# A two-layer decoder on one core: its two sequences put one stage apart in a single job list

**Profile.** One profiled execution on the slowest core, in us unless ns is written; L12 is line 12 of the kernel. 1 busy time (PEld: TensorE's weight loads), 2 busy tenths in 40 slices (PEclk: granted clock), 3 DMA queues, 4 the chain that ended last, 5 costly groups with the idle time before them and its releaser, 6 DMA issues.

```text
span 469.8 us, 6364 instructions
## 1 busy us (share of the span) xinstructions
PE 377.7 (80%) x2210; PEld 186.0 (40%) x2210; DVE 299.5 (64%) x688; ACT 201.7 (43%) x381; POOL 120.7 (26%) x105
## 2 busy tenths in 40 slices
PE   3888878789988697988888844288999999999535
PEld 2333324245455342333435500143444455456414
DVE  4677834657724646767743899547777876763575
ACT  2255562355462621455343721023555466555141
POOL 8000000045663000000000124100546545568022
PEclk9899997999999766799797875568999999999956
DMA  7832200003000200320200000000032312300000
GB/s 219 212 73 64 54 16 0 22 2 80 12 2 2 89 0 0 77 60 2 67 3 1 2 1 0 0 0 23 13 80 67 79 27 66 80 0 1 1 1 22
DMA packets 18127, 17.85 MB, mean 38 GB/s; under 512 B 5424, under 2 KB 12336, under 8 KB 18096
## 3 DMA queue, kind: packets, MB, share of 16 engines
q1 hardware_dynamic: 18096, 17.45, 15.3%
HBM read 6.11 MB, written 0.26 MB: 14 GB/s over the span
## 4 chain that ended last, share of the span: by engine, by line
PE 62%; DVE 27%; ACT 5%; issue 4%; DMA 1%; POOL 1%; SPq 0%; DVEq 0%; POOLq 0%
PE ACC L650 10%; PE PS L621 9%; PE PS L530 6%; DVE mx L1131 6%; PE PS L542 4%; PE PS L525 4%; DVE mx L1133 3%; PE PS L514 3%; PE ACC L668 3%; PE PS L527 2%; PE PS L586 2%; DVE V L1370 2%; PE PS L734 2%; PE ACC L643 2%; PE PS L539 2%
## 5 line engine op out<-in xcount | busy, mean ns | idle before, releaser
L965 ACT ACTIVATE Pr<-PS 128x512 f32<-128x512 f32 x160 | 90.8, 590 | 63.3 <-PE PS L621 34.8
L477 POOL TENSOR_TENSOR Psum<-Pr 128x512 f32<-128x512 f32 x24 | 31.1, 1297 | 136.7 <-ACT Pr L965 136.2
L1133 DVE TENSOR_REDUCE mx<-PS 128x1 f32<-128x512 f32 x96 | 60.0, 681 | 7.7 <-PE PS L542 7.6
L621 PE MATMUL PS<-Q,K 128*128 128x256 f16 x384 | 56.4, 275 | 2.2 <-issue 1.3
L650 PE MATMUL ACC<-Pr,V 128*64 128x256 f32 x384 | 55.9, 396 | 0.0
L621 PEld LDWEIGHTS PS<-Q,K 128*128 128x128 f16 x384 | 34.9, 98 | 26.6 <-issue 16.7
L1131 DVE TENSOR_REDUCE mx<-PS 128x2 f32<-128x512 f32 x64 | 39.7, 683 | 2.3 <-PE PS L539 2.0
L479 POOL TENSOR_TENSOR Psum<-Psum,Pr 128x512 f32<-128x512 f32 x24 | 30.4, 1267 | 39.3 <-ACT Pr L965 39.3
L1197 DVE TENSOR_TENSOR Zs<-ACC,Zs 128x256 f32<-128x256 f32 x24 | 10.2, 425 | 44.6 <-ACT Zs L981 44.6
L542 PE MATMUL PS<-K,Q 128*128 128x512 f16 x96 | 35.0, 386 | 4.0 <-DVE mx L1133 2.0
L530 PE MATMUL PS<-wv_c,ctxT 96*128 96x512 f32 x48 | 33.5, 847 | 1.5 <-issue 0.9
(11 more groups left out here) (250 smaller groups left out, 589.6 us busy)
## 6 DMA issues: line engine op xcount, KB each, us to landing
K<-Kh SPq DMA_DIRECT2D x48, 128.0 KB, 2.3
K<-Kl SPq DMA_DIRECT2D x24, 128.0 KB, 2.4
Q<-Ql SPq DMA_DIRECT2D x24, 64.0 KB, 2.0
Q<-mrow SPq DMA_DIRECT2D x44, 1.0 KB, 1.7
wq_c<-in_c_Wq_dram SPq DMA_DIRECT2D x1, 512.0 KB, 9.2
wo_c<-in_c_Wo_dram SPq DMA_DIRECT2D x1, 512.0 KB, 9.4
Pr<-in_ctx_dram SPq DMA_DIRECT2D x1, 384.0 KB, 3.6
wk_c<-in_c_Wk_dram SPq DMA_DIRECT2D x1, 384.0 KB, 6.8
```

The source lines that it names most:

```text
L477: alone(nc.gpsimd.tensor_tensor(t, p[:, 0, :], p[:, 1, :], ALU.add), "sums_done")
L621: last = mm(dst[:, h * S:(h + 1) * S], K_[:, u % 3, h, keys], Q_[:, u % 3, h, b * S:(b + 1) * S], start=(first == 0), stop=(first == 1))
L965: A(Pr[:, n % 3, half * 512:(half + 1) * 512], SC3[:, m % 3, :], ACT.Exp, scale=ph.scale).then_inc(sem("exp_done"), 1)
L1133: last = v.tensor_reduce(mx[:, u % 2, t, i % 2:i % 2 + 1], src, AX, ALU.max)
```

**Timings so far.**

| | us |
|---|---|
| median of 3 runs (lowest to highest) | 466.44 (465.77 to 470.6) |
| span of the profiled execution | 469.8 |
| TensorE busy in it | 377.7 (80%) |
| VectorE busy | 299.5 (64%) |
| ScalarE busy | 201.7 (43%) |
| GpSimd busy | 120.7 (26%) |

**Reference program.**

```python
x = x + attn0(ln(x))          # A: 16 heads of 8, softmax over 256 tokens, plus ln(x) itself
x = x + cross0(ln(x), ctx)    # X: 8 heads of 64, softmax over 512 context tokens
x = x + mixer(ln(x))          # F: 16 heads of 8; tokens are put in two classes by a similarity
                              #    scaled with its min and max over BOTH sequences; keys of the
                              #    other class are masked; the first 5 tokens get both classes
x = x + delta(ln(x))          # D: state = state*(1 - b*k*k) + b*v*k, step by step over tokens
x = x + cross1(ln(x), ctx)    # Y: 16 heads of 64, softmax over 512 context tokens
x = x + ffn(ln(x))            # E: 128 -> 512, gelu, layernorm, 512 -> 128, ternary weights
```

**Change tried.** The program is written anew. `plan()` makes one list of jobs; all five engines walk that list and do their part of each job. A unit is now four or two heads of ONE sequence, with two chunks; sequence 1 runs one stage behind sequence 0 (A0 A1 X0 X1 F0 F1 Y0 Y1), so that the end of a stage of one sequence, its layer norm, and the delta rule stand among the chunks of the other. A unit's maxima are turned in its predecessor's second and last chunk. All projections from x and the context are three fp16 products (high x high, high x low, low x high) in place of one fp32 product. The wide queries' high halves are put in place by DMA and no longer by VectorE copies; a head of a unit now takes its own set of placing DMAs per sequence. The square roots are Ln and Exp with a Newton step, so no other activation table than that of gelu is loaded. The class rows of the mixer go in by DMA and no longer as matmuls.

```diff
-        self.U = heads // self.hu
...
-                jobs = [mx(u + 1, 0, 4), mx(u + 1, 4, 8),
-                        one("turn", u + 1, 2) + one("q", u + 2) + one("k", u + 2), []][c]
...
-                jobs = [mx(u + 1, 0, 1) + (one("k", u + 2, 1) if u >= 1 else []) + mx(u + 1, 1, 4),
-                        mx(u + 1, 4, 8), one("turn", u + 1, 2) + one("q", u + 2), one("k", u + 3)][c]
...
+COUNT = {"A": 4, "X": 4, "F": 4, "Y": 8}
+UNITS = [(p, b, u) for p in "AXFY" for b in range(B) for u in range(COUNT[p])]
...
+    def chunk(self, a, k, aux):
+
+        parts = [("sc", a, (k, 0)), ("sc", a, (k, 1))] + self.open
+        aux = list(aux)
+        if self.ended is not None:
+            aux.insert(min(2, len(aux)), ("den" if a_wide(self.ended) else "zt", self.ended, 0))
+            self.ended = None
+        while parts or aux:
+            self.jobs += parts[:1] + aux[:1]
+            parts, aux = parts[1:], aux[1:]
+        self.close()
+        self.open = [("pv", a, (k, 0)), ("pv", a, (k, 1))]
...
+            if k == 0:
+                jobs = (prep(a + 2) if left >= 2 else []) + (mx(a + 1, 2) if left >= 1 else [])
+            else:
+                jobs = (turn(a + 1) if left >= 1 else []) + (key(a + 3) if left >= 3 and p in "XY" else []) + \
+                    (mx(a + 2, 0, 2) if left >= 2 else [])
+            o.chunk(a, k, between.get(r, [])[:1] + jobs[:2] + between.get(r, [])[1:] + jobs[2:] + extra.get(r, []))
...
+    zt = o.flush()
+    o.add(*step(0, 1), zt, ("rm", 1, 0), *step(0, 2, *key(Y0)), *step(0, 3, ("zT", 2, 1)), *step(0, 4, ("out", 2, 1)), ("ln1", 3, 1),
+          *step(0, 5, *key(Y0 + 1)), ("ln2", 3, 1), *step(0, 6, ("xT", 3, 1)), *step(0, 7, *key(Y0 + 2)), ("dp", 1, 0),
+          ("do", 0, 0), ("dv1", 0, 0), ("dp", 1, 1), ("dv2", 0, 0), ("dp", 1, 2), ("dy", 0, 0), ("dn", 1, 0), ("dw", 0, 0), *norm(4, 0),
+          ("dt", 1, 0), ("xT", 4, 0), *prep(Y0), ("dt", 1, 1), *prep(Y0 + 1), ("res", 4, 0), *step(1, 0), *mx(Y0), *turn(Y0),
+          *step(1, 1, *mx(Y0 + 1, 0, 2)), *step(1, 2))
...
+            def rows(a):
+
+                p, b, u = UNITS[a]
+                consumed(sp, "turn", a, 0)
+                for j in range(2 if a_wide(a) else 4):
+                    dst = Q12[64 - 64 * j:65 - 64 * j, w_at[a] % 3, 2 + j, :] if a_wide(a) else \
+                        Qr[MAXROW:MAXROW + 1, b, u % 3, j, :]
+                    sp.dma_start(dst, mrow[j:j + 1, a % 2, :]).then_inc(sem(f"rows{a % 2}"), 16)
...
+                    for dst, src in ((K1[own, r, h, :], Kh[own, e, :]), (K1[other, r, h, :], Kh[own, e, :]),
+                                     (K2[own, r, h, :], Kl[own, e, :])):
+                        sp.dma_start(dst, src).then_inc(sem(f"placed_k{e}"), 16)
...
+                for h in range(2):
+                    own, other = slice(64 * h, 64 * h + 64), slice(64 - 64 * h, P - 64 * h)
+                    sp.dma_start(Q12[own, r, h:h + 3:2, :], Qh[own, e, :].unsqueeze(1).to_broadcast([64, 2, S]))\
+                        .then_inc(sem(f"placed_q{e}"), 16)
+                    sp.dma_start(Q12[other, r, h, :], Ql[own, e, :]).then_inc(sem(f"placed_q{e}"), 16)
...
+            def three(dst, left, right, start=True, stop=True):
+
+                (lh, ll), (rh, rl) = left, right
+                mm(dst, lh, rh, start=start, stop=False)
+                mm(dst, lh, rl, start=False, stop=False)
+                return mm(dst, ll, rh, start=False, stop=stop)
...
+            def inverse_root(dst, between, src, n):
+
+                A(between, src, ACT.Ln).then_inc(sem("act_ln"), 1)
+                act.wait_ge(sem("act_ln"), n)
+                return A(dst, between, ACT.Exp, scale=-0.5)
...
-                            for h in range(2):
-                                own = slice(64 * h, 64 * h + 64)
-                                for Q_ in (Q1, Q2):
-                                    last = v.tensor_copy(Q_[own, u % 3, h, :], high[own, :])
```

More of the change, by code:

```diff
@@ L57, in constants @@
     c[:, C_ID:C_ID + P] = np.eye(P)
[L58 to L64, removed]
+    c[:, C_NQ] = -1.0 * (p // 32 == 1)
+    c[:, C_NK] = -1.0 * (p // 32 == 2)
     half = np.zeros((P, NCH), np.float16)
@@ L67, in constants @@
         half[:, R_SEL + j * P:R_SEL + (j + 1) * P] = p[:, None] == (p[None, :] // 8) * 8 + j
-    half[0, R_POS:R_POS + P] = row == 25
-    half[0, R_NEG:R_NEG + P] = row == 26
+    for j in range(4):
+        half[0:96, R_BLK + j * S:R_BLK + (j + 1) * S] = ((p[0:96] % 32) // 8 == j)[:, None]
+    half[NEGROW, R_QX:R_QX + 16 * REG] = 1.0
     return c, half
[L73 to L85, removed]
-        self.U = heads // self.hu
[L87 to L119, removed]
-                jobs = [mx(u + 1, 0, 4), mx(u + 1, 4, 8),
-                        one("turn", u + 1, 2) + one("q", u + 2) + one("k", u + 2), []][c]
[L122 to L131, removed]
-                jobs = [mx(u + 1, 0, 1) + (one("k", u + 2, 1) if u >= 1 else []) + mx(u + 1, 1, 4),
-                        mx(u + 1, 4, 8), one("turn", u + 1, 2) + one("q", u + 2), one("k", u + 3)][c]
[L134 to L144, removed]
@@ new lines @@
+COUNT = {"A": 4, "X": 4, "F": 4, "Y": 8}
+UNITS = [(p, b, u) for p in "AXFY" for b in range(B) for u in range(COUNT[p])]
+AT = {unit: a for a, unit in enumerate(UNITS)}
+SCALE = {"A": 8 ** -0.5, "F": 8 ** -0.5, "X": 64 ** -0.5, "Y": 64 ** -0.5}
+SMALL = [a for a, (p, b, u) in enumerate(UNITS) if p in "AF"]
+WIDE = [a for a, (p, b, u) in enumerate(UNITS) if p in "XY"]
+NORM = {"A": 0, "X": 1, "F": 2, "Y": 4}
+BANKED = ("cT", "kq", "k", "q", "v", "v8", "max", "turn", "zT", "out", "xT", "cq", "cs", "rs", "rt", "rv", "rz",
+          "dp", "dt", "dj", "do", "dy", "dw", "tg", "tt", "eh", "et", "eo")
@@ new lines, with __init__, add, close @@
+class Order:
+    def __init__(self):
+        self.jobs, self.open, self.ended = [], [], None
+    def add(self, *jobs):
+        self.jobs += jobs
+    def chunk(self, a, k, aux):
[9 more added lines that the diff above has]
+        self.open = [("pv", a, (k, 0)), ("pv", a, (k, 1))]
+    def close(self):
+        if self.open and self.open[1][2] == (1, 1):
+            self.ended = self.open[0][1]
+            if not a_wide(self.ended):
+                self.jobs.append(("zc", self.ended, 0))
+        self.open = []
+    def flush(self):
+        self.jobs += self.open
+        self.close()
+        a, self.ended = self.ended, None
+        return ("den" if a_wide(a) else "zt", a, 0)
@@ L147, with nth @@
+ORDER = plan()
+BANK = {job: n for n, job in enumerate(job for job in ORDER if job[0] in BANKED)}
+def nth(*kinds):
+    return {job: n + 1 for n, job in enumerate(job for job in ORDER if job[0] in kinds)}
 INPUTS = {
@@ L212, in decoder @@
[L212 to L220, removed]
@@ new lines, in decoder @@
+        for i, n in enumerate(("d_Wk", "d_Wq", "d_Wv", "d_Wg")):
+            raw[n] = late[:, 3072 + i * D:3072 + (i + 1) * D]
+        raw["d_Wbeta"] = late[:, 3584:3584 + H16]
+        old = wx["X"][:].bitcast(F32).rearrange("p a b c -> p (a b c)")
+        wfc, wpj, lnw1 = (old[:, i * 512:(i + 1) * 512] for i in range(3))
+        small = wr["A"][:].rearrange("p a u r c -> p (a u r c)")
+        lnb1 = small[:, 0:1024].bitcast(F32)
+        fcT, pjT = small[:, 1024:1536], small[:, 1536:2048]
@@ new lines, in decoder, with consumed, free @@
+        n_exp = nth("sc")
+        n_mask = nth("kq")
+        n_high = {job: i + 1 for i, job in enumerate(j for j in ORDER if j[0] in ("kq", "k", "q"))}
+        n_norm = nth("ln1", "dv1", "ev1")
+        n_xn = nth("ln2")
+        w_at = {a: i for i, a in enumerate(WIDE)}
+        s_at = {a: i for i, a in enumerate(SMALL)}
+        def consumed(engine, *job):
+            engine.wait_ge(sem(f"aux_free{BANK[job] % 3}"), BANK[job] // 3 + 1)
+        def free(ins, job):
+            ins.then_inc(sem(f"aux_free{BANK[job] % 3}"), 1)
@@ new lines, in bank, with placed, rows_sent, chunk @@
+        def bank(job):
+            return AUX[:, BANK[job] % 3, :]
+        def placed(engine, kind, a):
+            i = w_at[a]
+            engine.wait_ge(sem(f"placed_{kind}{i % 2}"), (i // 2 + 1) * 16 * (6 if kind == "k" else 4))
+        def rows_sent(engine, a):
+            same = [y for y in range(a + 1) if y % 2 == a % 2]
+            engine.wait_ge(sem(f"rows{a % 2}"), 16 * sum(2 if a_wide(y) else 4 for y in same))
+        def chunk(a, k):
+            return 2 * a + k
+        def tokens(b):
+            return slice(b * S, (b + 1) * S)
@@ new lines, in sums @@
+            def sums(a, k):
+                c = chunk(a, k)
+                i = w_at[a]
+                if i >= 2 and k == 0:
+                    pool.wait_ge(sem("den_ready"), WIDE[i - 2] + 1)
+                pool.wait_ge(sem("exp_done"), n_exp["sc", a, (k, 1)])
+                e = Pr[:, c % 3, :].rearrange("p (k hq) -> p k hq", k=2)
+                t = Psum[:, i % 2, :]
+                if k == 0:
```

(113 more changed lines are left out.)

1827 lines of the change are left out of this document (832 added, 995 removed).

**Estimate beforehand.** Taken as bounds: TensorE in most of Y, VectorE in A and F, with time lost between stages. Sum: 466 - 106 (gaps) + 45 (small units) + 20 (wide units) + 5 (delta steps) = 430 us, range 390 to 470.

**Effect.** The kernel now needs 42.9% more time.

| | before | after |
|---|---|---|
| median, us (lowest to highest) | 467.1 (465.77 to 470.6) | 667.25 (664.99 to 668.81) |
| span of the profiled execution, us | 469.8 | 666.3 |
| mean granted TensorE clock in it | 0.873 | 0.753 |

The new kernel is slower: 1.429 times the time before, 95% interval 1.422 to 1.435, or 200 us more. 430 us was forecast, with 390 to 470 as the range. Where several executions were timed, those in the chip's faster state are compared; one of the four of experiment 5 (594.39 us) wasn't in it and is left out.

A forecast was written before the change was run, and what follows sets the result against it.

The forecast's parts named there:

- VectorE for the pacer: Stages A and F of the kernel before: VectorE was taken to set their pace, while TensorE bounds most of Y.
- Gaps, 106 us saved (24 + 35 + 32 + 15): Stretches A to X, X to F, F to Y, after Y: the other sequence's chunks fill most of them, 106 us saved.
- Small units, 45 us lost: Stages A and F: sixteen half-size units, 9.1 us each against about 6 before, lose about 45 us with the first stage's start.
- The chain of 9.1 us: Small unit: projection, q/k split, four maxima, turn, copy, four row issues and landing take 9.1 us in all.
- Wide units, 20 us lost: Stages X and Y: 24 units lose about 20 us, fewer keys made ahead included.
- 5 us for the delta steps: Stage Y: delta steps standing among its chunks give back some 5 us of the saving.
- Units of 7.5 us: Wide unit: 12 issues on one queue take 7.1 us, the rows' chain 7.5 us, against 7.2 us each before.
- TensorE's cheaper projections: Projections on TensorE get cheaper, but that pays only where TensorE ends last; no size in the sum.
- The strongest other side, 490 us: Rows' chain and queue add up, engines wait for others' latencies at boundaries: 490 us; slower by over 1% had chance 0.15.
- Its first half: In the 490 us case: rows' chain and queue add up, so each of 40 units waits another 1.5 us.

The follow-up runs named there:

- experiment 5: Wide units' queries made half a unit earlier, against the new kernel with the joint Ln and Exp table loaded at the start: 585.82 us, 1.257 times before.

**Why the prediction was wrong.**

The kernel got slower, 467.1 to 667.25 us, 1.429 times (1.422 to 1.435), where 430 us was forecast. All of the loss lies inside the four attention stages, which grew from 231.7 to 484.6 us: 149.8 us of that is idle time of TensorE, 65.7 us is its busy time that left the gaps between the stages, and 37 us is busy time that came on top. Between the stages 56.0 us were saved. Three parts make up the 200 us: surplus table loads (68.5 us) and dependent jobs too close to each other (52 us), both shown by taking them away, and what is left (80 us): an overlap that wins next to nothing while the stages wait more, which is read from the traces and tried in one place only.

1. **Activation tables, 68.5 us.** The old program loaded the joint table of Ln and Exp by name in four places; the new one kept only the place after gelu, near its end. It now loads a table 86 times, at 1.28 us, where the old one did 7 times: up to that place each layer norm and each denominator of a wide unit loads one table for Ln and another for Exp. With one line added that loads the joint table by name at the start of ScalarE's program, the kernel took 598.7 us. With its four lines taken out, the old kernel took 509.85 us (one execution), 42.4 us more than with them. The forecast said nothing of tables: of the lines that the diff took away it looked only at those that compute. Loads count as busy time of ScalarE, which rose from 201.7 to 320.6 us.

2. **Dependent jobs too close in the list, 52 us.** Each engine walks the same list in order, so a consumer that stands next to its producer makes its whole engine wait, with everything behind it. In the kernel with the table line, TensorE waited 32.4 us for the layer norms' result before its transposition and 24.5 us for the rows of maxima. Putting the wide units' queries and the small units' maxima and turn half a unit earlier, and the layer norms' transpositions inside the stages one chunk later, gave 546.88 us with the same jobs. Part of the gain came with TensorE's clock: the same 2396 matmul records were busy for 394.9 us before the moves, at a granted clock of 0.786 in the profiled execution, and for 372.7 us after them, at 0.816. Moving maxima and turn alone, in all units, gave nothing (594.8 us): TensorE's wait for the rows went from 24.5 to 7.9 us, and its wait for the placed queries from 13.4 to 45.1 us.

3. **What is left, 80 us: the moved work was no filler, and the stages wait more.** The forecast read the stretches between the stages as lost time, and took 106 us off for filling them with the other sequence's chunks. But TensorE was busy for 141.3 of those 206.8 us before, and in the attention stages it was already busy for 216.2 of 231.7 us (99% in Y). In A and F too, where the forecast took VectorE for the pacer, TensorE was the busier of the two: 81 and 87% against 70 and 72%. Work of TensorE moved from the gaps into the stages is paid there, but for those 15.5 us. The runs agree: in the kernel of 546.88 us the gaps are 72.6 us shorter, with 69.6 us less of TensorE's work in them, and the stages have 69.5 us more of it. The gaps' idle time of TensorE, the part that an overlap could have won, went from 65.5 to 62.6 us.

   For five steps of the delta rule's recurrence it was tried: run ahead of Y instead of among its chunks, they left the time unchanged (545.22 us), with 13.1 us less in Y's first four units (5.7 us of it TensorE's work) and 11.2 us more ahead of them. For the layer norms, output projections and the feed-forward part it is read from the stretches and wasn't tried apart.

   So next to nothing was won to set against the losses: on top of the moved work the stages have 76.9 us more idle time of TensorE, even in the kernel of 546.88 us, and that is what is left of the loss. A part came in with moved work that waits on other engines, as the steps do (7.4 of their 13.1 us). For the rest the likely reason is that 40 units of half the size repeat the fixed chain of split, maximum, turn, issue and landing twice as often, with less work to stand beside it. No run set the unit's size back, so this is argued and not shown, and the cause of that idle time stays open.

The terms of the sum, one by one:

- *Gaps, 106 us saved (24 + 35 + 32 + 15).* Measured 56.0 us (24.0, 4.1, 21.2, 6.8), and given back in the stages. This is the step that failed in kind: time between stages was taken for idle time.
- *Small units, 45 us lost.* The chain of 9.1 us from a unit's split to its rows' landing fits A, whose units took 9.3 us on average (from one unit's first exponential to the next's) with the table line; F's took 10.8 us. With maxima and turn alone half a unit sooner A's took 7.2 us, so the chain did pace them. A and F together grew by 82.2 us in the new kernel, table loads and moved work included, and by 40.8 us in the kernel of 546.88 us.
- *Wide units, 20 us lost, and 5 us for the delta steps.* X and Y grew by 170.6 us. This is the largest term in the sum, mis-sized by about seven times. Units of 7.5 us were forecast from twelve issues on one queue; with the table line they took 11.3 us in X and 12.3 us in Y on average. The forecast put into them neither the moved work nor the table loads, and its pacer was the wrong one: in Y the issuing queue of the new kernel stood waiting for the rows' copy and the splits for 102.3 of 212.55 us. Relieving it bought nothing either: with two issues fewer and copies on VectorE the kernel got 17 us slower, and with the rows on ScalarE's queue 21 us slower, though both put new work on another engine.
- *TensorE's cheaper projections.* They don't show as a gain: its busy time rose from 377.7 to 409.7 us at a granted clock of 0.753, from 0.873 before. The 384 matmul records of the wide units' products with the values took 448 ns each, before 396. In Y the granted clock was 1.00 before (2.4 GHz throughout), at 99% busy, and 0.85 on average after, at 66%. Busy share and clock don't go together everywhere: from X to F before, 81% busy, it was 0.74, and in A, 81% busy too, 1.00.
- *The strongest other side, 490 us,* had its mechanism right, engines waiting for each other's latencies in one list, and its size at 60 us; the closeness of jobs alone was worth 52 us, and up to 77 us of idle time left in the stages may belong to it. Its first half, every unit waiting for its rows, was the smaller part: TensorE's waits for the rows' DMAs came to 31.9 us in the new kernel, those for the layer norms' results to 48.0 us.

Of the load the Trainium skill, page "ScalarE: Activation LUTs", section "What ACT_TABLE_LOAD costs", says that it takes about 1283 ns, and with a drain of 1380 ns about 2.66 us for a switch. The load's length agrees to the nanosecond; the drain isn't in this trace, where Ln starts 0.01 us behind its load and the load 0.02 us behind the activation before it, and the net price was 0.89 us a load. The Trainium skill's section "Table sets: the hidden batching unit", on the same page, says that ln followed by exp needs one load, since `natural_log_exp_and_others` holds both. Here that held only where the program had loaded that set by hand (7 loads in the old kernel, 9 with the line added); elsewhere there were two loads for each pair.

**What to carry to other kernels.**

Before time between stages is counted as won by overlap, read each engine's busy time inside it and in the stage that is to take the work: a stage takes in work of its busiest engine for nothing only in that engine's idle time, here 15.5 us of TensorE's in the four stages. When a kernel is written anew, go through the lines without arithmetic that fall away (table loads, preloads, waits, priorities) as carefully as through the others. In a list that every engine walks in order, the distance between a producer and its consumer is a cost of its own, and must be moved for the whole chain at once.

**What the runs showed of the hardware.**

The built program puts a table load before each Ln and each Exp that follows it, although one table holds both, until that table is loaded by name. The timeline of ScalarE in the kernel after, around one denominator (start, length, what):

```profile
588.30 1.28 ACT L954 ACT_TABLE_LOAD   x1
589.59 0.38 ACT L954 ACTIVATE Zs<-ACC 128x256 f32<-128x256 f32 x1
589.99 1.28 ACT L956 ACT_TABLE_LOAD   x1
591.29 0.42 ACT L956 ACTIVATE Zs<-Zs 128x256 f32<-128x256 f32 x1
```

Two loads of 1.28 us stand beside 0.8 us of work. Behind the one line that loads the joint table by name (L1020) none of the last four denominators has a load:

```profile
607.42 1.28 ACT L1020 ACT_TABLE_LOAD   x1
...
615.53 0.38 ACT L954 ACTIVATE Zs<-ACC 128x256 f32<-128x256 f32 x1 [0.51 <-PE ACC L648]
```

An issue of a DMA isn't free on an engine that computes: with 112 rows sent from ScalarE, 61.1 us of idle time before its exponentials are put down to issuing, 0.55 us for each row on average.
